# The last two or three row sums of x move from ScalarE to VectorE in five of eleven exact steps

**Profiler page.** How to read it: one execution, slowest core, us unless ns; L and a number is a source line. 1 busy time by engine, 2 the same in 40 slices (tenths; PEclk the granted TensorE clock), 3 DMA queues, 4 the chain that set the end, 5 groups by cost and what they waited for, 6 DMA issues and landing times. The chain is left out here.

```text
span 490.8 us, 4571 instructions; the slowest of 8 cores (484.7 to 490.8 us)
## 1 busy us (share of the span) xinstructions
PE 320.6 (65%) x1417; PEld 232.1 (47%) x1417; DVE 425.4 (87%) x653; ACT 388.9 (79%) x781; POOL 79.4 (16%) x48
## 2 busy tenths in 40 slices
PE   0582784783774585975875975956867913689923
PEld 0572773682663462562553552654543701456403
DVE  6886879889997998599899899899987876697996
ACT  5279669769789687998897898898698997674860
POOL 0063014013021242130140140140110110000000
PEclk9996587786985585995995996976797976576976
DMA  8300000000000000000000000000000000000000
GB/s 210 119 1 1 0 1 0 0 2 0 1 1 0 0 1 2 0 0 2 0 0 0 1 1 0 1 1 0 1 1 1 1 0 1 21 0 0 1 0 22
DMA packets 2041, 4.86 MB, mean 10 GB/s; under 512 B 480, under 2 KB 1120, under 8 KB 1888
## 3 DMA queue, kind: packets, MB, share of 16 engines
q1 hardware_dynamic: 2016, 4.56, 3.3%
HBM read 4.30 MB, written 0.26 MB: 9 GB/s over the span
## 5 line engine op out<-in xcount | busy, mean ns | idle before, releaser
L548 ACT ACTIVATE x_links<-x_links 128x383 f32<-128x383 f32 x176 | 89.9, 536 | 3.2 <-POOL x_links L343 3.2
L343 POOL TENSOR_SCALAR x_links<-x_links 128x1016 f32<-128x1016 f32 x22 | 39.6, 1799 | 276.8 <-DVE x_links L742 184.0
L752 DVE TENSOR_REDUCE h_sums<-h_links 128x8 f32<-128x3064 f32 x22 | 72.5, 3338 | 6.6 <-ACT h_links L535 6.5
L432 PE MATMUL side<-hs_all,wT 128*128 128x512 f32 x96 | 54.6, 690 | 28.3 <-ACT gate L581 26.8
L386 PE MATMUL x_prod<-x_diag,st_hh 128*128 128x256 f32 x88 | 40.2, 456 | 21.4 <-ACT x_grid_part L515 21.3
L742 DVE TENSOR_TENSOR_SCAN x_links<-keep,x_grid_part 128x1024 f32<-128x1024 f32 x22 | 50.9, 2314 | 2.5 <-ACT x_grid_part L515 2.5
L742 DVE TENSOR_TENSOR_SCAN h_links<-keep,h_grid_part 128x1024 f32<-128x1024 f32 x22 | 50.4, 2330 | 0.1
L522 ACT COPY x_links<-x_prod 128x512 f32<-128x512 f32 x44 | 37.6, 861 | 8.5 <-PE x_prod L386 7.6
L528 ACT ACTIVATE x_links<-x_links 128x512 int8<-128x512 uint8 x22 | 42.7, 1943 | 0.7
L372 PE MATMUL x_prod<-ones,bias_in 128*128 128x512 f32 x44 | 25.6, 582 | 26.0 <-DVE x_diag L263 17.7
L581 ACT ACTIVATE gate<-side,scale 128x512 f32<-128x512 f32 x48 | 33.1, 708 | 10.4 <-PE side L432 10.1
(11 more groups left out here) (187 smaller groups left out, 935.7 us busy)
## 6 DMA issues: line engine op xcount, KB each, us to landing
hs_all<-in_xT_all SPq DMA_DIRECT2D x1, 2048.0 KB, 11.0
gate<-in_w_ffn SPq DMA_DIRECT2D x1, 576.0 KB, 12.1
gate<-in_x_rep SPq DMA_DIRECT2D x1, 352.0 KB, 3.3
gate<-in_wx_rep SPq DMA_DIRECT2D x1, 256.0 KB, 5.5
gate<-in_wh_rep SPq DMA_DIRECT2D x1, 256.0 KB, 5.7
xT_own<-in_xT_own SPq DMA_DIRECT2D x1, 256.0 KB, 12.3
x_own<-in_x_own SPq DMA_DIRECT2D x1, 256.0 KB, 2.4
out<-x_own SPq DMA_DIRECT2D x2, 128.0 KB, 1.9
```

The source lines that it names most:

```text
L343: nc.gpsimd.tensor_scalar(minus_slots(c)[:, rows, 0:P - 1], prefix_slots(c)[:, rows, 0:P - 1], -1.0, 1.0, ALU.mult, ALU.mult).then_inc(neg ...
L432: nc.tensor.matmul(side[n % SIDE_BANKS][:, :], wT[:, j, m, :], token_chunk(c), start=True, stop=True).then_inc(y_ready, 1)
L548: nc.scalar.activation(row, row, ACT.Copy, accum_out=sums[X][:, n:n + 1]).then_inc(x_rows_summed, 1)
L752: return v.tensor_reduce(sums[H][:, rows], links[H][:, rows, 0:CHAIN - 1], AX.X, ALU.add)
```

**Starting point.**

| | before |
|---|---|
| time, median of 3 | 491.05 us |
| profiled execution: its own time | 492.61 us |
| its span on the slowest core (core 2) | 490.8 us |
| spans of the eight cores | 484.7 to 490.8 us |
| VectorE busy | 425.4 us, 87% |
| ScalarE busy | 388.9 us, 79% |
| TensorE busy | 320.6 us, 65% |
| GpSimd busy | 79.4 us, 16% |
| mean granted TensorE clock, core 2 | 0.794 |

**Reference program.**

```python
xw = jnp.einsum('ntd,dh->nth', x, Wx) + b
def step(prev_h, xw_t):
    next_h = jnp.tanh(xw_t + prev_h @ Wh)
    return (next_h, next_h)
_, hs = jax.lax.scan(step, h0, jnp.swapaxes(xw, 0, 1))
...
x = act_qdq(x)
up = act_qdq(x @ lpbq_dequant(w_up).T)
gate = act_qdq(x @ lpbq_dequant(w_gate).T)
sig = fixed_qdq_u16(jax.nn.sigmoid(gate))
gate = act_qdq(gate * sig)
o = act_qdq(gate * up)
return o @ lpbq_dequant(w_down).T
```

**Modification.** In exact steps 1, 4 and 10 ScalarE leaves out the last two of its rows of x, in steps 3 and 9 the last three. VectorE sums them with one reduce, issued after h's two reduces and the step's small side work, and before the bias is added. It adds 2 or 3 to the same semaphore that ScalarE's rows count up.

```diff
+        VECTOR_ROWS = {1: 2, 3: 3, 4: 2, 9: 3, 10: 2}
...
                 fold_x(t, ROWS_BESIDE_GRID[-1], OWN // 2)
                 slot = GRID_SLOT + 1
                 side_work(t, slot)
-                fold_x(t, OWN // 2, OWN)
+                fold_x(t, OWN // 2, OWN - VECTOR_ROWS.get(t, 0))
...
+            def fold_last_x(u, n):
+
+                dve.wait_ge(x_made_odd, PARTS * (u + 1))
+                dve.wait_ge(negated[X], PARTS * (u + 1))
+                v.tensor_reduce(sums[X][:, OWN - n:OWN], links[X][:, OWN - n:OWN, 0:CHAIN - 1], AX.X, ALU.add) \
+                    .then_inc(x_rows_summed, n)
...
                 weights_side(t)
+                if t in VECTOR_ROWS:
+                    fold_last_x(t, VECTOR_ROWS[t])
                 add_bias(t)
```

**Estimate beforehand.** ScalarE's row sums were taken to set the step's end while VectorE idles before the bias addition. Five steps' gains sum to 6.1 us, 5.5 after hand-over costs: forecast 485.6 us, range 484.0 to 488.8.

**Outcome.** Faster: a run takes 0.98% less time than it did.

The kernel became faster: 486.62 us (median of 5) against 491.05 us before (median of 5 on the same chip). The ratio is 0.9902 with a 95% interval of 0.9872 to 0.9931, so 4.4 us by the medians and 4.8 us by the ratio.

A forecast was written before the change was run, and what follows sets the result against it.

The forecast's parts named there:

- The size of the waits and of the new instruction: VectorE before x's bias addition: sum takes 0.83 us (two rows) or 1.25 (three), leaving 1.27, 1.52, 1.33, 1.91, 1.34 us idle.
- What each step gains: Exact steps 1, 3, 4, 9, 10: smaller of ScalarE's earlier release and VectorE's remaining idle time; 1.01, 1.52, 1.01, 1.52, 1.01 us.
- Step 3: Exact step 3, three rows moved: gain 1.52 us, with VectorE's sum and ScalarE's last row ending almost exactly together.
- Step 4: Exact step 4, two rows moved: VectorE's 2.16 us wait for ScalarE shrinks, gaining 1.01 us.
- VectorE's sum ends no later than ScalarE's last row: First copy of x's low products now also waits for VectorE's sum, claimed to end no later than ScalarE's last row.
- The gain should carry on, because ScalarE and TensorE move up too: After ScalarE's last row: its next work moves up, and TensorE's products and side tiles with it, so the gain lasts.
- the allowance of 0.1 us a step: Each changed step: some 0.1 us taken off for the new instruction's completion and hand-over, leaving 5.5 us of gain.
- The way to the slower side: Wait only moves, or VectorE's instruction lies on the path; half of 5.0 us added, nothing gained: 493.5 us; slower 0.03.

**Why the prediction was nearly right, and where it failed.**

**The main cause.** VectorE stood idle before it could add the bias to x's sums, because ScalarE's last rows of x came last: 2.10, 2.77, 2.16, 3.16 and 2.17 us in the five steps on the slowest core. After the change 0.7 us of these 12.4 are left. With the rows taken from ScalarE and given to nobody, the kernel took 485.26 us; with VectorE's new instruction alone, ScalarE keeping its rows, it took 491.4 us against 490.84. The gain is ScalarE's rows, and it is had because VectorE had the idle time for them. The change took 486.62 us.

**The size of the waits and of the new instruction: right within some 0.1 us.** Forecast were 0.83 us for two rows and 1.25 for three, and 1.27, 1.52, 1.91 and 1.34 us of idle time left in steps 1, 3, 9 and 10. The instruction took 0.94 and 1.35 us, and with ScalarE's rows kept the idle time left on core 2 was 1.28, 1.49, 1.93 and 1.28 us.

**What each step gains: right in three of five.** Forecast were 1.0 us for two rows and 1.5 for three. Taken from one bias addition to the next, steps 1, 9 and 10 became 1.2, 1.7 and 0.9 us shorter on the mean of the cores. Step 3, forecast at 1.5 us with both engines' ends meeting, became 1.1 us shorter. The forecast had taken its wait of 2.77 us from one core. On the five cores that waited 2.8 us the step became 1.4 us shorter; on the other three the wait was only 1.9 us, and there it became 0.6 to 0.8 us shorter. On all eight VectorE's three rows ended last after the change, with no idle time left before the bias addition.

**Step 4: the step that failed.** The prediction gave it 1.01 us, read from one core on which VectorE waited 2.16 us for ScalarE. In that step VectorE's four token subtractions take 2.5 us or 7.3 us, depending on whether GpSimd or VectorE stands still while the other runs. With 7.3 us, h's sums and not ScalarE's rows end last. That was so on three of eight cores before, where the wait does not exist, and on seven after. There the two rows on VectorE lie whole on the path. With ScalarE doing all its rows in step 4 and the rest of the change kept, steps 4 and 5 together took 71.9 us on such cores, with it 73.8, and in the trace 1.7 us of that stand where the two moved rows act. The whole kernel then took 484.43 us, a gain of 6.3 us from four steps where the change has 4.8 from five; the intervals of these two gains just overlap. With an added wait that puts VectorE's subtractions first on every core, step 4 did bring its 1.06 us. By the medians the change then gained 6.7 us, with too wide an interval (3.9 to 8.3 us for its gain on the kernel before) to tell that from 4.8. So the term was right where the subtractions take 2.5 us and had the wrong sign where they take 7.3. That the count of cores rose from three to seven is not shown to be the change's doing: with VectorE's reduce alone, which left the step almost at its old place in time, it was six.

**"VectorE's sum ends no later than ScalarE's last row": wrong in step 4.** On a core where the subtractions took 7.3 us, ScalarE's last row was done at 186.2 us and its copy of x's low products stood 2.83 us for VectorE's sum, which ended at 191.0. That new wait is 0.75 us of the loss, at the start of step 5.

**"The gain should carry on, because ScalarE and TensorE move up too": right, and needed.** With dummy rows that kept ScalarE as busy as before, and the bias addition as early as in the change, the kernel took 488.96 us: about half of the gain went, and VectorE stood 4.49 us for TensorE at the start of step 10 instead of 2.21.

**A gain that nobody had forecast.** After the bias addition of step 3, VectorE stands still in the midst of its tanh chain while GpSimd spreads x. The bias addition came 2.3 us earlier after the change, GpSimd's instruction only 1.0 us (mean of the cores). So the chain meets it later and waits less for it. From the bias addition to the next expansion of the state it was 15.85 us before and 14.84 after, 1.0 us beyond the gain of the rows. Without it, the loss of step 4 would have shown more.

**The sum.** Forecast 485.6 us, measured 486.62, inside the range of 484.0 to 488.8. Of the gain of 5.5 us 4.4 came by the medians, and the interval of the ratio is 3.4 to 6.3 us, so the 1.1 us between them are not clear of noise and need no cause. In the two profiled executions the cores' spans fell by 5.9 us on the mean. Steps 1, 3, 9 and 10 gave 4.9 of these (forecast 5.1 before the allowance of 0.1 us a step). Steps 4 and 5 together gave 0.5, and that with the unforecast 1.0 us in it, so that step 4's own term, forecast at 1.0, came out as a loss. Step 2 took back 0.5. Another 1.0 us came ahead of the first bias addition (0.5), where nothing was changed, and after step 10 (0.5). That a term of the wrong sign left the total so near is in part luck. The way to the slower side, 493.5 us, was that VectorE's instruction lies whole on the path where ScalarE isn't last; it did happen, in one step of five.

**What to carry to other kernels.**

Work moves free of charge into an engine's idle time only in the steps, and on the cores, where that idle time exists: read the wait step by step and on every core, not on one, before it goes into a table of steps. When an idle engine takes work from the engine it waits for, the gain lasts only if what hangs on the relieved engine moves up as well; dummy work in the place of the moved work shows it in one run. Where two engines can meet with either of two outcomes, keep added work out of that step, or order them first. Ordering alone is no gain: the kernel before with the added wait took 1.0011 of its time (0.9987 to 1.0036).

**What the runs showed of the hardware that was not expected.**

VectorE and GpSimd stood still behind each other for whole instructions. In step 4, the four subtractions (128x1024, f32) took 2.48 us and GpSimd's negation 3.79 us, or 7.27 and 1.92 us, with the same 0.17 us between their starts. In the second case VectorE's first subtraction still took 0.67 us. Its second and third did not; they are these, from VectorE's timeline on core 2 after the change, where GpSimd's negation started at 176.54 us and its spreading of x at 178.41 us:

```profile
176.96 2.05 DVE L907 TENSOR_SCALAR hs_all<-hs_all 128x1024 f32<-128x1024 f32 x1
178.93 4.12 DVE L907 TENSOR_SCALAR hs_all<-hs_all 128x1024 f32<-128x1024 f32 x1
```

Each had started after GpSimd's. But in the first case the second subtraction started just as late, 0.41 us after GpSimd's negation (179.64 against 179.23 us on core 2 before), and took 0.69 us while GpSimd stood. What decides between them wasn't found; a wait on GpSimd's side left 2.47 or 2.48 us for the subtractions on all eight cores of both executions profiled with it.

The same meeting stretches VectorE's small instructions of tanh in step 3. Two instructions of that chain from VectorE's timeline, with GpSimd's spreading beside them, core 2 before:

```profile
157.91 3.86 POOL L263 TENSOR_TENSOR x_diag<-mask,x_piece 128x2048 fp32r<-128x2048 f32 x1 [6.82 <-issue]
157.92 0.49 DVE L793 TENSOR_TENSOR terms<-coeff,back 128x176 f32<-128x176 f32 x1
158.22 3.96 DVE L800 TENSOR_TENSOR terms<-v_split,sq_split 128x352 f32<-128x352 f32 x1
```

The 3.96 us instruction takes 0.53 us when it is issued again at 162.45 us. After the change it was a scan that was caught, 3.94 us instead of 1.26. Both read two tiles in SBUF. The instruction at 157.92 us, which also reads two and started 0.01 us after GpSimd's, took 0.49 us here, but 3.9 us on cores 0 and 1, where it started 0.06 and 0.12 us after. The standstills fit the Trainium skill, "SBUF — State Buffer", section "SBUF: two separate sides", by which a VectorE instruction with two SBUF inputs also competes with GpSimd for the shared ports.

Step 2 gave back 0.5 us on the mean of the cores, and most of it by TensorE's clock: it became 1.4 to 1.5 us longer on cores 0 to 3 and stayed or became shorter on the others. The matmuls that spread the state over the partitions took 1.04 us before and 1.85 us after on core 2, from the timeline of TensorE before and then after:

```profile
99.88 1.04 PE L472 MATMUL h_prod<-h_split,select 128*128 128x16 f32 x8
```

```profile
98.33 1.85 PE L473 MATMUL h_prod<-h_split,select 128*128 128x16 f32 x8
```

The granted clock of the stretch was 1.00 (2.4 GHz) before, from 97.4 to 100.9 us, and 0.50 (1.2 GHz) after, from 97.4 to 100.2 us. VectorE's wait for these matmuls was 2.63 us instead of 1.40. TensorE had stood idle 2.34 us just before in the one kernel and 2.33 in the other, so the idle time right ahead of it does not tell the two apart.
